# Spacing the first gathers of an embedding tower with register moves instead of additions in memory

### What is the reference?

```python
e = jnp.stack([tbl_0[ids[:, 0]], ..., tbl_39[ids[:, 39]]], axis=1)   # (2048, 40, 64)
p = e[:, rowidx]                                                     # all 780 pairs of fields
q = e[:, colidx]
z = jnp.einsum('bie,fie,bif->bi', p, param, q)
h = jnp.concatenate([z, dense_ctx], axis=1)
h = jnp.maximum(h @ W_top1 + b_top1, 0.0)
h = jnp.maximum(h @ W_top2 + b_top2, 0.0)
y = h @ W_top3
```

### Which lines change?

Behind each of the first twelve gathers the addition is replaced: GpSimd issues a no-op of the engine that raises a semaphore, waits for it, and then moves zero into a register nine times. From the thirteenth gather on the additions are as they were, their semaphore counted from zero.

```diff
-SPACE = 240
+EARLY_GATHERS, MOVES, SPACE = 12, 9, 240
...
+        gather_issued = sem("gather_issued")
...
+            idle = pool.alloc_register("idle")
...
                         k = 2 * BLOCKS * n + 2 * c + x
-                        if k:
-                            pool.wait_ge(spaced, k)
+                        if k < EARLY_GATHERS:
+
+                            pool.engine_nop().then_inc(gather_issued, 1)
+                            pool.wait_ge(gather_issued, k + 1)
+                            for _ in range(MOVES):
+                                pool.reg_mov(idle, 0)
+                            continue
+                        if k > EARLY_GATHERS:
+                            pool.wait_ge(spaced, k - EARLY_GATHERS)
                         pool.tensor_tensor(space[:, 1, :], space[:, 0, :], space[:, 0, :], ALU.add
                                            ).then_inc(spaced, 1)
```

### What did one profiled run look like?

One profiled execution on the slowest core, in us unless ns is written; L12 is line 12 of the kernel. 1 busy time (PEld: TensorE's weight loads), 2 busy tenths in 40 slices (PEclk: granted clock), 3 DMA queues, 4 the chain that ended last, 5 costly groups with the idle time before them and its releaser, 6 DMA issues.

```text
span 202.7 us, 4067 instructions; the slowest of 8 cores (198.0 to 202.7 us)
## 1 busy us (share of the span) xinstructions
PE 191.4 (94%) x1494; PEld 117.4 (58%) x1494; DVE 140.8 (69%) x141; ACT 14.3 (7%) x34; POOL 95.4 (47%) x125
## 2 busy tenths in 40 slices
PE   6269999979999999999999999999999999999995
PEld 5047446635665555566555556666555566668582
DVE  0099999957877778877777897878788978880000
ACT  2000000100000000010000000010000100010032
POOL 0699899889888888899888000000000000000000
PEclk9958999999999999999999999999999999999999
DMA  3899960214397676574345432323331000000000
GB/s 47 203 180 270 265 229 17 63 39 116 23 334 226 172 212 178 186 232 156 89 126 126 110 101 64 97 80 83 99 107 52 2 3 0 2 3 0 0 0 3
DMA packets 13148, 21.76 MB, mean 107 GB/s; under 512 B 2709, under 2 KB 2854, under 8 KB 13128
## 3 DMA queue, kind: packets, MB, share of 16 engines
q1 hardware_dynamic: 10758, 19.13, 32.7%
q0 software_dynamic: 1920, 1.97, 5.3%
q10 hardware_dynamic: 450, 0.40, 1.4%
HBM read 21.48 MB, written 0.00 MB: 106 GB/s over the span
## 4 chain that ended last, share of the span: by engine, by line
PE 89%; DMA 4%; another core or an unknown queue 3%; SPq 1%; ACT 1%; issue 1%; ACTq 0%
PE T L402 46%; PE z L416 21%; PE T L366 9%; PE T L441 6%; DMA looked_tables<-tbl 4%; PE turn L378 3%; PE turn L366 2%; PE T L470 2%; PE z L423 1%; SPq L230 1%; PE T L476 1%; ACT pT L282 0%; PE z L428 0%; ACT h L309 0%
## 5 line engine op out<-in xcount | busy, mean ns | idle before, releaser
L349 DVE TENSOR_TENSOR prod<-T,pT 128x1024 f32<-128x1024 f32 x100 | 116.1, 1218 | 31.8 <-PE T L402 22.6
L402 PE MATMUL T<-pT,w 64*128 64x256 f32 x800 | 97.8, 389 | 1.2 <-ACT pT L282 1.2
L402 PEld LDWEIGHTS T<-pT,w 64*128 64x128 f32 x800 | 74.3, 186 | 29.5 <-issue 23.7
L259 POOL DMA_INDIRECT stage<-tbl,idx x60 | 57.6, 961 | 14.7 <-POOL space L266 9.0
L416 PE MATMUL z<-prod,consts_sb 128*32 128x512 f32 x384 | 46.2, 598 | 0.0
L266 POOL TENSOR_TENSOR space<-space 128x240 f32<-128x240 f32 x60 | 37.2, 620 | 1.1
L324 DVE TENSOR_SCALAR onehot<-looked_ids_sb,row_of_sb 125x512 f32<-125x512 int32 x40 | 24.5, 689 | 8.8 <-DMA row_of_sb<-row_of 8.8
L366 PE MATMUL T<-onehot,looked_tables 125*64 125x256 f32 x128 | 18.3, 426 | 6.2 <-DMA looked_tables<-tbl 5.8
L416 PEld LDWEIGHTS z<-prod,consts_sb 128*32 128x32 f32 x384 | 10.0, 109 | 22.3 <-issue 22.3
L366 PEld LDWEIGHTS T<-onehot,looked_tables 125*64 125x64 f32 x128 | 10.0, 152 | 14.8 <-issue 13.5
L282 ACT COPY pT<-turn 128x256 f32<-128x256 f32 x16 | 6.0, 372 | 104.5 <-PE turn L378 70.3
(11 more groups left out here) (19 smaller groups left out, 13.0 us busy)
## 6 DMA issues: line engine op xcount, KB each, us to landing
w<-param SPq DMA_DIRECT2D x50, 256.0 KB
looked_tables<-tbl SPq DMA_DIRECT2D x10, 224.0 KB
w_sb<-w SPq DMA_DIRECT2D x7, 256.0 KB, 3.6
looked_ids_sb<-looked_ids SPq DMA_DIRECT2D x4, 256.0 KB
stage<-tbl,idx POOLq DMA_INDIRECT x60
w_sb<-w SPq DMA_DIRECT2D x1, 512.0 KB
looked_tables<-tbl SPq DMA_DIRECT2D x10, 26.0 KB
looked_ids_sb<-looked_ids ACTq DMA_DIRECT2D x1, 256.0 KB, 6.3
```

Source lines behind the costliest of these rows:

```text
L259: pool.indirect_dma_start(out=stage[:, n, c, x, :], out_offset=None, in_=tables[f][:, :], in_offset=bass.IndirectOffsetOnAxis(ap=idx[:, c, ...
L349: dve.tensor_tensor(prod[:, b % PROD_RING, half, :, :, :], T_slot(h).rearrange("p (t v n) -> p t v n", t=2, v=UNITS_PER_HALF), couples_of( ...
L402: mm = pe.matmul(T_slot(h)[:, UNIT * t + B * v:UNIT * t + B * (v + 1)], w[rows, b % W_RING, cols], pT[rows, couple, :], start=True, stop=True)
```

### How fast was the old version?

| | before |
|---|---|
| time, median of 3 runs | 202.65 us (202.36 to 202.70) |
| the profiled execution, its own time | 204.29 us |
| its span on the slowest core (core 3) | 202.7 us |
| spans of the cores | 198.0 to 202.7 us |
| TensorE matmul busy | 191.4 us (94%) |
| VectorE busy | 140.8 us (69%) |
| GpSimd busy | 95.4 us (47%) |
| GpSimd gathers, L259 | 60, 57.6 us |
| GpSimd additions, L266 | 60, 37.2 us |
| VectorE onehots, L324 | 40, 24.5 us |

### Did it help?

The edit cost 1.7% of the run time.

The changed kernel is slower. In the first measurement its four executions took 204.50, 206.71, 209.69 and 231.8 us, against 202.33 to 202.70 us; the ratio to the kernel before is 1.0166, 95% interval 1.0117 to 1.0214. Measured a second time it came to 1.0415 (1.0346 to 1.0485).

The account below looks back on a forecast made before the run. The prediction took TensorE, first by itself and then held by VectorE's onehots, as the bound where the change acts. It summed 202.65 - 2.1 us from the look-up to about 200.6 us, range 199.6 to 202.3 us.

Parts of the forecast that it names:

- TensorE is first its own bound in the look-up, then VectorE's; the additions slow the onehots: Look-up matmuls, couples 0 to 3: TensorE bounds, then VectorE; each addition on GpSimd holds VectorE up about 0.71 us.
- 2.2 us are gained on the look-up: Last 13 look-up slices: 8.0 us at VectorE's pace would become 5.9 us at 0.45 us a slice.
- TensorE is slow at half clock at the start: Look-up start: TensorE at half clock lags the onehots until 19 slices are done at 22.67 us; no gain before.
- If the gathers themselves slow VectorE, half of the gain is left: Onehots beside a gather's last part: if the gather slows VectorE there, perhaps half of the gain is left.
- The gathers are issued long before they are turned, so a somewhat different spacing shouldn't cost: First twelve gathers on GpSimd: issued long before their rows are turned, so somewhat different spacing should cost nothing.
- The moves would space the gathers less; crowded table loads as the way to a slower kernel: Kernel start: closer gathers crowd table loads, first look-up 0.5 us later, onehots gain nothing: 203.2 us; chance of slower 0.07.

### Why was the prediction wrong?

The main cause of the measured outcome is that VectorE's fast onehots, once no addition of GpSimd slows them, can hold a gather on GpSimd from one onehot to the next, up to the end of their unbroken run. In the profiled execution of the changed kernel the third gather of core 3 took 12.93 us instead of 0.95 us and ended 0.12 us behind the last of the forty onehots. The gathers behind it were late: TensorE waited four times for gathered rows, 9.1 us in all, and ran at a granted clock of 0.57 after the longest wait. The other seven cores ended at 196.2 to 199.4 us, the held one at 208.0 us. With a break in VectorE behind every second onehot and all else as changed, no gather lasted over 1.19 us and the kernel took 201.05 us.

- **TensorE is first its own bound in the look-up, then VectorE's; the additions slow the onehots.** Right. The onehots went from 0.61 us to 0.40 us each without the additions.
- **2.2 us are gained on the look-up** (2.1 us in the sum). Right in kind and near in size: from the first look-up to the first bilinear matmul took 17.8 us before and 16.0 us after on the mean of the cores, and the first bilinear matmul came 2.06 us earlier. Without the register moves, where gathers were held too but one execution in four was late, the kernel took 200.49 us; that this is near the 200.6 us predicted for the change shows that the gain was summed about right, not that the prediction held. That TensorE is slow at half clock at the start cost less than argued: cores at full clock from 8 us on needed 15.5 to 16.9 us too.
- **If the gathers themselves slow VectorE, half of the gain is left.** This fell: beside a gather, held or not, the onehots kept their pace of 0.40 us.
- **The gathers are issued long before they are turned, so a somewhat different spacing shouldn't cost.** This is the step that failed. It took the length of a gather, 0.95 to 1.10 us in the records of the slowest core, as a property of the gather, when it does not hold beside the faster onehots: one gather took 12.93 us. The addition's hold on VectorE was counted as a cost alone, and nothing was put down for what the faster onehots might do to GpSimd. On the slow core the reserve was there and was used up: TensorE was ready to turn couple 7 at 40.75 us (46.49 less the wait of 5.74 us); the last of its gathers starts at 32.08 us on an undisturbed core, and at 43.89 us on the held one.
- **The moves would space the gathers less; crowded table loads as the way to a slower kernel.** It was the other way: the cycle grew to 2.27 us, as nine moves take 0.52 us and then 0.72 us pass before the next gather, which the addition had covered. By itself this makes no core late (201.05 us with the breaks in VectorE's run and the moves), but after a hold it leaves less time to catch up: with a gather held for 6.72 us and no moves a core ended at 197.5 us, with one held for 7.39 us and moves a core ended at 204.8 us. That is one core of each kind.

The Trainium skill, SBUF — State Buffer, "SBUF: two separate sides", says that an operation of VectorE in a mode that uses two ports and an operation of GpSimd take a shared pair of ports as an exclusive lock, each for its whole length, that VectorE's operations with two inputs contend only with reads of GpSimd, and that GpSimd needs the pair to write the descriptors of its own DMAs. In the same section, under "A bandwidth-pool intuition that's wrong (but worth ruling out)", it puts the moment at which the blocked one goes on at about 115 ns behind VectorE's end. The traces agree with the form, if the onehot of 0.40 us is taken to be in such a mode: with one input a gather was held for 12.93 us, with two none took over 1.42 us. They agree with the delay (0.12 us). They differ in the extent: the wait was not for one operation but for 33 of them. That it goes on because each onehot begins before the one ahead has ended is argued, and this can't be all of it, as most gathers got in beside onehots with the same overlap.

What stays open: why one gather is held and another, which starts at the same point of an onehot, gets in within 1.05 us. Five of the 16 profiled cores of the changed kernel had a held gather. In these 16 and in the eight with nine more onehots behind the forty, all 13 held gathers were among the 65 that started 0.14 us before an onehot's end, and the other 52 of these were not held. How the additions kept the gathers free is open as well. They did not break VectorE's run: on all eight cores of the kernel before each onehot begins 0.08 us before the end of the one ahead, as in the changed kernel, and yet no gather took over 1.10 us. What they did is to slow the onehots (two of three begin 0.73 us behind the one ahead instead of 0.40 us) and to fix the moment at which a gather starts; the additions were not varied, so which of the two matters isn't shown.

### What carries over to other kernels?

Before work that looks like idle filler is taken off one engine, ask what it slows or times on another: a second engine that is set free can hold back the first. When GpSimd issues DMAs beside a long run of fast one-input operations of VectorE, put a wait of VectorE for its own result into the run every microsecond or so; here that cost 0.13 us an operation (0.53 us in place of 0.40 us) and took away delays of up to 13 us. And judge a kernel of eight cores by all its cores and several executions: a delay by chance on one core in three is the time of nearly every execution.

### What did the runs show of the hardware?

- A gather that GpSimd issues can be held for 13.33 us by VectorE operations of 0.40 us each. It ended 0.12 us behind the end of one of them, in 15 of 18 cases the first that the next one overlapped by at most 0.03 us, in one by 0.06 us, and in two in the middle of a run with the usual overlap of 0.08 us.
- The same compare written with two inputs ran 24.17 us without a break, with the same overlap, and no gather beside it took over 1.42 us.
- An addition of 128x240 elements on GpSimd stretches the two one-input operations of VectorE that it meets from 0.40 us to 0.73 us, start to start; the gather's own 0.94 us doesn't.
- A register move on GpSimd takes about 0.06 us (nine in 0.52 us), and a gather begins 0.72 us after the moves in front of it, unless the issue is hidden behind an addition (0.16 us).
